# Early expert tiles from three pairs of heads instead of five, turned before the last convolution, with banks of their own

**Trace summary.** The page is one execution under the profiler, slowest core; times in us unless marked ns, Lnnn a source line. Parts: engine busy times, 40 slices in busy tenths (PEclk is TensorE's granted clock), DMA queues, the critical chain, the costliest instruction groups (busy, mean ns, idle before and its releaser), DMA issues.

```text
span 385.3 us, 6395 instructions
## 1 busy us (share of the span) xinstructions
PE 338.0 (88%) x1463; PEld 237.3 (62%) x1464; DVE 214.6 (56%) x517; ACT 149.1 (39%) x398; POOL 176.1 (46%) x157
## 2 busy tenths in 40 slices
PE   1888999799988929678699999999999999999990
PEld 0443655455544415345478888888888888888870
DVE  3479899969989972225667753333333333333320
ACT  3563765647544213363266422222222222222210
POOL 5555968898989722424113322233333222333331
PEclk9999999989999975689999999999999999999996
DMA  4799976667742121216222233333223332322100
GB/s 135 209 263 351 298 235 223 196 207 216 241 164 68 56 65 41 88 33 165 38 55 32 52 55 57 52 53 53 41 41 53 54 55 45 55 40 40 23 2 0
DMA packets 37896, 39.99 MB, mean 104 GB/s; under 512 B 5360, under 2 KB 32752, under 8 KB 37872
## 3 DMA queue, kind: packets, MB, share of 16 engines
q1 hardware_dynamic: 30144, 30.75, 26.7%
q0 software_dynamic: 7152, 8.43, 13.2%
q10 hardware_dynamic: 576, 0.53, 0.5%
HBM read 26.14 MB, written 16.56 MB: 111 GB/s over the span
## 4 chain that ended last, share of the span: by engine, by line
PE 55%; DVE 6%; issue 5%; ACT 2%; POOL 2%; DMA 1%; POOLq 1%; SPq 0%; DVEq 0%; ACTq 0%
PE conv_ps L1129 25%; PE rank_ps L1171 8%; PE gate_ps L1171 8%; PE mix_ps L1161 4%; PE conv_ps L1109 4%; PE conv_ps L1171 2%; PE vc_ps L1097 2%; DVE z L743 2%; POOL kv L443 1%; PE conv_ps L1023 1%; PE gate_ps L1049 1%; ACT W13h L292 1%; DMA out_dram<-ys,idx 1%; DVE W13l L297 1%; DVE gT L942 1%
## 5 line engine op out<-in xcount | busy, mean ns | idle before, releaser
L502 POOL DMA_INDIRECT out_dram<-ys,idx x39 | 60.7, 1558 | 148.8 <-ACT ys L664 141.2
L1023 PE MATMUL conv_ps<-kv,toep 128*128 128x512 f32 x192 | 91.3, 621 | 0.8 <-ACT bias_pp L614 0.8
L942 DVE COPY gT<-mix_ps 128x512 f32<-128x512 f32 x35 | 24.2, 692 | 92.3 <-PE mix_ps L1161 92.3
L1129 PE MATMUL conv_ps<-W13h,xTh 128*128 (+1 forms) x140 | 64.1, 458 | 0.0
L443 POOL TENSOR_TENSOR kv<-vcT 128x1024 f32<-128x1024 f32 x30 | 57.9, 1953 | 6.5 <-ACT vcT L549 5.6
L1023 PEld LDWEIGHTS conv_ps<-kv,toep 128*128 128x128 f32 x192 | 36.2, 198 | 38.6 <-issue 37.4
L1129 PE MATMUL conv_ps<-W13h,xTl 128*128 (+1 forms) x140 | 55.4, 396 | 0.0
L1129 PE MATMUL conv_ps<-W13l,xTh 128*128 (+1 forms) x140 | 55.3, 395 | 0.0
L743 DVE TENSOR_TENSOR z<-conv_ps,vcT 128x1024 f32<-128x1024 f32 x32 | 38.9, 1217 | 10.7 <-PE conv_ps L1023 10.5
L466 POOL DMA_INDIRECT regions<-rows,dest x32 | 31.8, 992 | 23.5 <-DVE dest L816 16.1
L749 DVE TENSOR_REDUCE mixT<-z 128x128 f32<-128x1024 f32 x32 | 39.0, 1220 | 1.1
(11 more groups left out here) (155 smaller groups left out, 453.1 us busy)
## 6 DMA issues: line engine op xcount, KB each, us to landing
W<-in_L_ffn_w_dram SPq DMA_DIRECT2D x24, 512.0 KB, 5.9
xin<-regions SPq DMA_DIRECT2D x39, 129.0 KB, 2.5
xr<-in_x_dram SPq DMA_DIRECT2D x16, 128.0 KB, 3.2
cr<-in_ctx_dram SPq DMA_DIRECT2D x16, 128.0 KB, 3.5
kpad<-in_L_xattn_k_dram SPq DMA_DIRECT2D x16, 128.0 KB, 3.3
toep<-kpad SPq DMA_DIRECT2D x16, 128.0 KB, 2.8
out_dram<-xn SPq DMA_DIRECT2D x16, 128.0 KB, 3.0
regions<-filler SPq DMA_DIRECT2D x11, 129.0 KB, 3.1
```

The lines of the kernel that those rows point to most:

```text
L502: pool.indirect_dma_start(out=out_rows, out_offset=bass.IndirectOffsetOnAxis(ap=idx[q4][:, :], axis=0), in_=ys[q][:, :], in_offset=None, b ...
L942: dve.tensor_copy(gT[:, q].rearrange("p m t -> p (m t)"), g).then_inc(s_gT, 1)
L1023: mm = pe.matmul(conv_ps[m][:, c * 512:(c + 1) * 512], toep[:, h % 3, (m - n) * P:(m - n + 1) * P], kv[:, h % 2, n].rearrange("p b j i -> ...
L1129: mm = pe.matmul(bank, x_part[:, r, m, :], w_part, start=(m == 0 and w_part is high and x_part is xTh), stop=(m == LB - 1 and x_part is xTl))
```

**Timings so far.**

- median of 3: 387.32 us (386.42 to 388.08)
- profiled execution, its own time: 387.02 us
- its span in the profile: 385.3 us
- TensorE matmul busy: 338.0 us (88%)
- VectorE busy: 214.6 us (56%)
- GpSimd busy: 176.1 us (46%)
- ScalarE busy: 149.1 us (39%)

**Task.**

```python
# mixing: layernorm, then per head an outer product of 8 x 8 row pairs, a causal convolution
# with that head's filter k, and a sum weighted by ctx
kv = vr[:, :, :, None, :] * x2r[:, :, None, :, :]
y = irfft(rfft(kv, n=2 * L) * rfft(k, n=2 * L))[..., :L]
y = y + kv * skip
x = x + einsum('bhijl,bhil->bhjl', y, x1r)
# experts: E = 8, TOPK = 2, hidden 256, inner 512
logits = 30.0 * tanh((xn @ w_gate) / 30.0)
probs = softmax(logits)                  # the two best of each token keep their weight
for e in range(E):
    h = silu(xn @ w1[e]) * (xn @ w3[e])
    out = out + h @ w2[e] * weights[:, e:e + 1]
x = x + out
```

**Modification.**

- The early tiles are filled from the rows of pairs 0 to 2 (before: 0 to 4), and their table is computed on VectorE in three pieces during heads 10, 11 and 12 (before: in one piece at head 15); a part of the table that only the later tiles need is computed after the mixing stage (`table_left`).
- The first two tiles are loaded ahead of head 14's issues on the DMA queue, and transposed ahead of the last convolution; ScalarE copies both at once.
- Early tiles have banks of their own (`early_a`, `early_b`); only the fourth tile's second product shares one. The numbers of their experts are read into registers once, and the products are cut in halves between which routing steps stand.
- The placement of pair 5 moves behind the last head's sums; choices and placements of pairs 6 and 7 stand ahead of the gates on VectorE, and their softmax ahead of the gates (Silu) on ScalarE.
- All scatters of heads 10 to 15 come behind the last `rstd2_of` and ahead of the first addition; the fills behind the regions are split 5 to 3 between two queues (before 4 to 4).

```diff
-    EARLY_PAIR = 4
+    EARLY_PAIR = 2
+    SP_FILLS = 5
+        early_a = [half[0], half[2], gate_ps[:, :], rank_ps[:, :]]
+        early_b = [half[1], half[3], mix_ps[:, :], half[1]]
...
@@ sync, loop over heads
             for t in range(H):
+                if t == H - 2:
+                    sp.wait_ge(s_taba, TABLE_A_ROWS)
+                    for h in range(2 * EARLY_PAIR + 2 - SLOTS, 2 * EARLY_PAIR + 2):
+                        scattered(sp, h)
+                    load_tile(0, 0)
+                    load_tile(1, 1)
...
-            sp.wait_ge(s_taba, TABLE_A_STEPS)
-            for h in range(2 * EARLY_PAIR + 2 - SLOTS, 2 * EARLY_PAIR + 2):
-                scattered(sp, h)
-            load_tile(0, 0)
-            load_tile(1, 1)
-            store_xn(H - 1)
             for s in range(2, EARLY):
                 load_tile(s, s % 2)
-            fill_behind(sp, 0)
+            store_xn(H - 1)
+            fill_behind(sp, 0, SP_FILLS)
...
@@ gpsimd
-                if t >= 5:
+                if 5 <= t < H - 1:
                     send(t - 5)
...
-            send(H - 5)
             rstd2_of(PAIRS - 1)
-            send(H - 4)
-            send(H - 3)
+            for h in range(H - 6, H):
+                send(h)
             for h in range(H - 4, H):
                 pool.wait_ge(s_xst[h % 4], (h // 4 + 1) * 16)
             add(0, 0)
-            send(H - 2)
-            send(H - 1)
             steps(pool, add, [0], TILES, 1, 4)
...
@@ scalar
+            def take_first_xT():
+
+                act.wait_ge(s_xTps, 2)
+                act.activation(xTe[:, :, :, :].rearrange("p q m t -> p (q m t)"), xT_bank[:, :], ACT.Copy).then_inc(s_xT, 2)
...
+            take_first_xT()
             take_xT2(PAIRS - 2)
-            take_xT(0, 0)
             soften(PAIRS - 2)
+            var2(PAIRS - 1)
+            make_rows(PAIRS - 1)
+            weigh(PAIRS - 2)
+            copy_rows(PAIRS - 1)
+            take_xT2(PAIRS - 1)
+            take_xT(2, 0)
+            soften(PAIRS - 1)
             gate(0, 0)
-            var2(PAIRS - 1)
-            weigh(PAIRS - 2)
-            make_rows(PAIRS - 1)
-            take_xT(1, 1)
-            take_xT2(PAIRS - 1)
-            weigh_y(0, 0)
-            soften(PAIRS - 1)
+            weigh(PAIRS - 1)
             gate(1, 1)
-            take_xT(2, 0)
-            weigh(PAIRS - 1)
+            gate(2, 0)
+            take_xT(3, 1)
+            fill_behind(act, SP_FILLS, E)
             act.wait_ge(s_mixps, H)
             act.wait_ge(s_base, H)
             act.wait_ge(s_z, H * LB)
+            gate(3, 1)
+            weigh_y(0, 0)
             high_chunks(act, 0)
-            fill_behind(act, 1)
-            gate(2, 0)
-            take_xT(3, 1)
             weigh_y(1, 1)
             high_chunks(act, 1)
-            gate(3, 1)
             weigh_y(2, 2)
             high_chunks(act, 2)
             take_xT(4, 0)
...
@@ vector
-                if t == H - 1:
-                    done = [0]
-                    table_early(table_link(s_taba, done))
...
+                if t == 2 * EARLY_PAIR + 6:
+                    table_full(early_link)
+                if t == 2 * EARLY_PAIR + 7:
+                    table_past(early_link)
+                if t == 2 * EARLY_PAIR + 8:
+                    table_early(early_link)
...
-            choose(PAIRS - 2)
+            place(PAIRS - 3)
             add_base(H - 1)
             moments(H - 1)
             moments_end(H - 1)
-            gate(0, 0)
-            place(PAIRS - 2)
             meta(0, 0)
             meta(1, 1)
-            take_gT(0, 0)
+            choose(PAIRS - 2)
+            place(PAIRS - 2)
+            done = [0]
+            table_left(table_link(s_tabl, done))
+            meta(2, 2)
             choose(PAIRS - 1)
-            gate(1, 1)
             place(PAIRS - 1)
             dve.wait_ge(s_next, PAIRS)
             dve.tensor_copy(fill_at[:, :], after_pair(PAIRS - 1)[0:1, :]).then_inc(s_fillat, 1)
-            meta(2, 2)
-            take_gT(1, 1)
+            gate(0, 0)
+            gate(1, 1)
+            gate(2, 0)
+            take_gT(0, 0)
+            meta(3, 3)
             done = [0]
             table_rest(table_link(s_tab, done))
-            gate(2, 0)
-            meta(3, 3)
+            take_gT(1, 1)
             take_gT(2, 0)
             gate(3, 1)
             low_chunks(dve, 0)
...
@@ tensor
+            def transpose_first_x():
+
+                for q in range(2):
+                    loads(pe, s_xin, q, q)
+                    for m in range(LB):
+                        mm = pe.transpose(xT_bank[:, (q * LB + m) * P:(q * LB + m + 1) * P],
+                                          xin[:, q, m * P:(m + 1) * P], ident[:, :])
+                mm.then_inc(s_xTps, 2)
...
                 skip_rows(t)
+                if t == H - 1:
+                    rank((t - 5) // 2)
+                    transpose_first_x()
                 mix_rows(t - 1)
...
                 conv(t, 1)
+                if t == H - 1:
+                    pe.wait_ge(s_taba, TABLE_A_STEPS)
+                    early_expert = [expert_of(n) for n in range(EARLY)]
...
+            def early_part(bank, n, which, m):
+
+                return pe.matmul(bank, xTe[:, n % 2, m, :],
+                                 W13[:, bass.ds(early_expert[n], 1), which, m, :].rearrange("p e n -> p (e n)"),
+                                 start=(m == 0), stop=(m == LB - 1))
...
-            pe.wait_ge(s_taba, TABLE_A_STEPS)
             pe.wait_ge(s_w, 3 * E * 16)
-            transpose_x(0, 0)
             pe.wait_ge(s_z, H * LB - 1)
-            early_h1(0)
+            early_h1(0, 0)
+            early_h1(0, 1)
+            mix_rows(H - 1)
             logits(PAIRS - 2)
-            mix_rows(H - 1)
-            transpose_x(1, 1)
-            early_h3(0)
+            early_h3(0, 0)
+            early_h3(0, 1)
+            pe.wait_ge(s_z, H * LB)
+            early_h1(1, 0)
             rank(PAIRS - 2)
-            early_h1(1)
-            transpose_g(0, 0)
+            early_h1(1, 1)
             transpose_rows(PAIRS - 1)
-            times_w2(0, 0)
+            transpose_x(2, 0)
+            early_h3(1, 0)
             logits(PAIRS - 1)
-            early_h3(1)
-            transpose_x(2, 0)
+            early_h3(1, 1)
+            pe.wait_ge(s_th, PAIRS)
+            early_h1(2, 0)
             rank(PAIRS - 1)
-            early_h1(2)
-            transpose_g(1, 1)
-            transpose_x(3, 1)
-            times_w2(1, 1)
-            early_h3(2)
-            early_h1(3)
-            transpose_g(2, 0)
-            times_w2(2, 0)
-            early_h3(3)
+            early_h1(2, 1)
+            pe.wait_ge(s_xn, H)
+            early_h3(2, 0)
+            early_h3(2, 1)
+            transpose_g(0, 0)
+            transpose_x(3, 1)
             pe.wait_ge(s_next, PAIRS)
-            transpose_x(4, 0)
-            transpose_g(3, 1)
+            early_h1(3, 0)
+            early_h1(3, 1)
+            transpose_g(1, 1)
+            times_w2(0, 0)
+            transpose_g(2, 0)
+            pe.wait_ge(s_ys, 1)
+            early_h3(3, 0)
+            early_h3(3, 1)
+            times_w2(1, 1)
+            transpose_g(3, 1)
+            times_w2(2, 0)
+            transpose_x(4, 0)
             times_w2(3, 1)
             late_h1(4, 0)
```

More of the change, by code:

```diff
@@ L129, in xattn_ffn_kernel @@
         one_row = sb("one_row", [1, E])
-        cnt_a = sb("cnt_a", [1, E])
+        cnt_a = sb("cnt_a", [1, E], I32)
         full_i = sb("full_i", [1, E], I32)
@@ L233, in xattn_ffn_kernel @@
         s_taba = sem("s_taba")
+        s_tabl = sem("s_tabl")
         s_fillat = sem("s_fillat")
-        s_fill = sems("s_fill")
+        s_fill = sem("s_fill")
         s_xin = sems("s_xin")
@@ L298, in low_chunks, with fill_behind @@
                                   ALU.subtract).then_inc(s_low, 1)
-        def fill_behind(eng, part):
+        def fill_behind(eng, begin, end):
             eng.wait_ge(s_fillat, 1)
-            for e in range(part, E, 2):
+            for e in range(begin, end):
                 at = eng.value_load(fill_at[0:1, e:e + 1], min_val=e * CAP, max_val=e * CAP + TOKENS)
-                eng.dma_start(regions[bass.ds(at, P), :], filler[:, :]).then_inc(s_fill[part], 16)
+                eng.dma_start(regions[bass.ds(at, P), :], filler[:, :]).then_inc(s_fill, 16)
         def is_pair(p):
@@ L362, in _, with load_tile @@
                 sp.dma_start(regions[E * CAP + n * P:E * CAP + (n + 1) * P, :], filler[:, :]).then_inc(s_fillw, 16)
-            for t in range(H):
+            def load_tile(s, q):
+                at = sp.value_load(tile_row[0:1, bass.ds(s, 1)], min_val=0, max_val=E * CAP + (SPARE - 1) * P)
+                after(sp, s_meta, s - 1)
+                after(sp, s_xTps, s - 1)
+                sp.dma_start(xin[:, q, :], regions[bass.ds(at, P), :]).then_inc(s_xin[q], 16)
+            for t in range(H):
+                if t == H - 2:
```

(129 more changed lines are left out.)

26 lines of the change are left out of this document (6 added, 20 removed).

**Estimate beforehand.** TensorE was taken to set the end through the split products' start: 165 us with work back to back, 172 with serial additions, 4 us for stalls and clock and 1 us for table steps; 20 us earlier, so 367 us, range 361 to 376.

**Effect.** Faster: a run takes 6.4% less time than it did.

The changed kernel takes 362.44 us (median of 4 runs, 361.07 to 363.17) against 386.87 us for the kernel before: a ratio of 0.936, 95% interval 0.932 to 0.940, or 24.4 us less. The profiled execution of the kernel after has a span of 361.4 us against 385.3.

The account below looks back on a forecast made before the run.

Parts of the forecast that it names:

- TensorE sets the end: Once the split products start at 192.45 us TensorE hardly stops, so the time moves with that start.
- the estimate of 28 us for the early tiles' work at the full clock: Between mixing stage and split products: eight early products of 1.88 us, four W2 products of 1.99, 5 us of small work.
- The wait for the first rows goes, and the first product follows the last convolution at once: Ahead of the first early product: early loading and transposing removes TensorE's 6.07 us wait for the early tile's rows.
- The products run at half the clock behind that wait: Early products after the wait for rows: granted clock 0.50, so 3.77 us each instead of 1.88.
- Own banks let the products of several tiles fill the waits for routing: Early tiles on TensorE: with own banks, products of several tiles fill the routing waits; no separate size given.
- Routing ahead of the gates, so that no gate waits behind a softmax: Early tiles: with routing placed first, no gate has to wait behind a softmax; no separate size given.
- The allowance of 4 us for leftover stalls and one more fall of the clock: Before the split products: 4 us added to their start for leftover stalls and a clock that falls once more.
- the 20 us of the forecast: Start of the split products: expected at 172 us instead of 192.45, 20 us earlier.
- The serial scatters make tile 4 late, loaded near 162 us: Last three pairs: twelve scatters one after another, 0.96 plus 0.30 us each, 15 us from near 142; tile 4 loaded near 162.
- The serial additions hold the later tiles for 2 to 3 us: Later tiles: additions run one after another and hold them 2 to 3 us, counted before the split products start.
- The table steps in earlier heads cost up to 1 us: VectorE in the mixing stage: nine table steps put into earlier heads, estimated to cost up to 1 us.

**Why the prediction was right, and where its steps were off.**

The prediction was 367 us, in a range of 361 to 376; the kernel takes 362.4 us, 24.4 us less than before. The main cause is that TensorE's work between the mixing stage and the split products no longer waits for the first tiles' rows and for the routing in between, and therefore keeps its full clock. From the last transposes of the mixing stage to the first split product (the products of the later tiles) it took 55.7 us before and takes 29.5 now. The difference is 8.3 us in front of the first early product, and behind it 10.1 us of busy time, for the same work at a granted clock of 1.00 and not 0.79 (37.2 to 27.1 us), and 7.9 us of waits (10.1 to 2.3). The start of the split products moves from 192.45 to 167.26 us, and 1.2 us are given back in the first split tiles. From there to the end both kernels take the same time, 186.4 and 186.5 us. That TensorE sets the end, so that the time moves with this start, was right, and so was the estimate of 28 us for the early tiles' work at the full clock (27.1).

The steps one by one:

- **The wait for the first rows goes, and the first product follows the last convolution at once: right.** It starts 0.15 us after the last transposes, where 8.4 us lay between. With only the load and the transposes of the first two tiles put back to their old places the kernel took 370.8 us (0.955 of the old kernel, where the whole change has 0.936), so their place is worth some 7 us of the whole.
- **The products run at half the clock behind that wait: right, and it is a cost of its own.** Eight extra matmuls in the waits of the old kernel ahead of its first early product, with no operand earlier, made the first product 1.94 instead of 3.77 us long and the kernel about 4 us faster (384.4 against 388.2). The Trainium skill, page "TensorE: Matmul & The Clock Gate", Part 1, says that "the default state is throttled, and activity releases the throttle"; this trace agrees, with a granted clock of 0.50 behind the idle time of 6.07 us and 1.00 where the extra matmuls filled it.
- **Own banks let the products of several tiles fill the waits for routing: wrong as a step by itself.** With the early load and own banks but the old order, the kernel took 370.5 us, against 368.2 with shared banks. The early tiles, from their first product to the first split product, took 37.3 against 37.5 us; most of the difference in time is the end of the mixing stage, 2.1 us later in that run. The new order is what brought the early tiles to 29.3 us. Whether it needs the banks is not shown, as no run has it without them.
- **Routing ahead of the gates, so that no gate waits behind a softmax: right in kind, but not alone.** The order and what came with it are worth 8 us, with the rows early or late; with the rows early they are 3.4 us of busy time, by the clock, and 4.6 us of waits. Two parts can be read from the traces. ScalarE loads its table once and not three times behind the mixing stage, at 1.28 us each, since the softmaxes are no longer cut by a gate; how much of these 2.6 us reached TensorE is not shown. And under the old order TensorE waits 2.30 us for the last early tile's gated rows, whose copy stands on VectorE behind 2.35 us of splitting weights; in the new order another tile's W2 product runs in that time. How the 8 us divide between the places of gates, scatters and half products was not tried.
- **The part that the prediction did not have: the second tile.** In the old kernel the copy of the second tile's rows stood on ScalarE behind the last head's normalising, so that TensorE waited 3.29 us for it and lost its clock a second time (0.50 in the stretch from 157 to 163 us). Turning the first two tiles together, alone, in the old kernel, gained 5.5 us (380.7 against 386.1); about 1.5 us of that is a later product that kept its clock behind a wait as long as before, which the edit does not explain. The change turns them together as part of its early load.
- **The allowance of 4 us for leftover stalls and one more fall of the clock was too large.** With the work back to back the split products were to start at 165 us, and with all allowances at 172; they started at 167.26. The clock stays at 1.00 through the early and the first split tiles, and TensorE is idle for 2.3 us from the first early product to the first split product. Most of what lies between the 20 us of the forecast and the 24.4 us measured is here and in the additions below.
- **The serial scatters make tile 4 late, loaded near 162 us: as forecast, and harmless, but with nothing to spare.** They run from 143.0 to 158.0 us, the load goes out at 161.7, and TensorE turns the tile at 163.74; its load of the rows as weights waited 0.25 us for them, behind other matmuls.
- **The serial additions hold the later tiles for 2 to 3 us: right in kind, about half the size, and in another place.** ScalarE waits 2.22 us for the landing of an addition and TensorE then 1.61 us. This falls behind the start of the split products and not in front of it. In the first split tiles TensorE's idle time grows from 0.8 to 2.5 us, its busy time falls from 5.6 to 5.1 us at the better clock (1.00 against 0.86), and the stretch grows from 6.5 to 7.6 us.
- **The table steps in earlier heads cost up to 1 us: nothing of it shows.** The mixing stage ended 1.1 us later than before in the changed kernel, but TensorE was already 1.1 us late at 91 us, and the first of the steps runs at 99.3 us. The lag comes from the clock: behind a wait of 2.1 us that both kernels have near 75 us, it was 0.57 and 0.75 in the stretches from 75 to 80 and 80 to 85 us, against 0.82 and 0.84 before. With the early load alone in the old kernel, the stage lost 0.5 us from 89 us to its end, with the same steps in it, and still ended 0.1 us earlier than before.

The early load alone in the old kernel gave almost four fifths of the gain (368.2 us, a ratio of 0.950), and the new kernel with only the load and transposes of the first two tiles put back late still seven tenths (370.8 us, 0.955). The start of the split products moves 18.5 us in the one, 17.7 in the other and 25.2 in the whole change, so some 11 us are counted twice. They fit what the two have in common: the two tiles turned together, which shortened the early tiles by 7.9 us, and the early table with the experts' numbers and the earlier pairs, with which 5.4 instead of 8.4 us lie in front of the first product even where its rows come late. These last were not tried apart.

**What to carry to other kernels.**

Where a row of in-order engines hands work to each other, look not at the longest wait alone but at what stands behind it in each engine's own queue: here a small copy of rows that TensorE had already turned stood on ScalarE behind a whole routing step. A wait of TensorE can be paid twice, once as idle time and once in the clock of the work behind it, and here throw-away matmuls in it took away the second, while loads moved ahead, so that it never opened, took away both. Test a part of a change both ways, alone on the old kernel and taken out of the new one; where the two gains add to more than the whole, look for the step that both contain.

**What the runs showed of the hardware.**

Extra work can shorten a kernel: 7.2 us of added matmul time (5.32 and 1.88), all in waits of the kernel before, gave a ratio of 0.990 (0.983 to 0.996).

Not every gap costs the clock. In the changed kernel idle times of 1.36 and 1.61 us, 4.9 us apart, left the granted clock at 1.00:

```profile
165.00:170.00 5.00, 3.64 (x18) 2.72 (x17) 1.68 (x6) 2.78 (x5) 1.54 (x2) 1.00 0.33 53
170.00:175.00 5.00, 2.46 (x12) 1.51 (x11) 3.29 (x4) 4.77 (x8) 1.84 (x2) 1.00 0.31 53
```

With the early load alone and the old order, the clock was 0.73 in the stretch from 150 to 155 us, which has gaps of 0.98 and 0.75 us with only a few small matmuls between them. The length of the gaps does not settle it either: behind gaps of 0.90 and 1.48 us with the same matmuls between them, the next product took 3.45 us in the kernel before and 1.98 us where its first two tiles were turned together.

A table load on ScalarE between a softmax and a gate held the engine for 1.30 us in the kernel before, from the end of Exp at 150.90 to the start of Silu at 152.20:

```profile
150.68 0.22 ACT L595 ACTIVATE ex<-th 128x16 f32<-128x16 f32 x1
150.91 1.28 ACT L655 ACT_TABLE_LOAD   x1
152.20 0.60 ACT L655 ACTIVATE act<-conv_ps 128x512 f32<-128x512 f32 x1
```

The Trainium skill, page "ScalarE: Activation LUTs", section "What ACT_TABLE_LOAD costs", puts a load at about 1283 ns, as here, and a whole switch at about 2.66 us with a drain; here the measurement decides, and the switch cost 1.30 us.
